# Dealing work between products and splitting y in place in a graph layer with attention and experts

**Trace summary.** One profiled execution on the slowest core, in us unless ns is written; L12 is line 12 of the kernel. 1 busy time (PEld: TensorE's weight loads), 2 busy tenths in 40 slices (PEclk: granted clock), 3 DMA queues, 4 the chain that ended last, 5 costly groups with the idle time before them and its releaser, 6 DMA issues.

```text
span 1606.6 us, 22632 instructions
## 1 busy us (share of the span) xinstructions
PE 1390.0 (87%) x7624; PEld 1170.1 (73%) x7624; DVE 950.3 (59%) x1881; ACT 437.1 (27%) x871; POOL 620.7 (39%) x560
## 2 busy tenths in 40 slices
PE   1469989859998869999969999666999999999996
PEld 1358778848778857777757777535897897897894
DVE  7966555645645368898866555595426436436431
ACT  2112011211111215565542000302324324324220
POOL 3588888888888702222211111003022122122210
PEclk9579999979999979999989999656999999999998
DMA  4320221230212230000036334407366566566531
GB/s 136 79 68 4 54 55 19 35 84 3 55 31 41 36 103 21 20 21 21 21 89 179 124 102 136 146 2 216 107 180 199 144 185 200 143 194 195 146 103 34
DMA packets 70381, 149.79 MB, mean 93 GB/s; under 512 B 19734, under 2 KB 30142, under 8 KB 70305
## 3 DMA queue, kind: packets, MB, share of 16 engines
q1 hardware_dynamic: 45400, 108.64, 21.9%
q0 software_dynamic: 22896, 38.65, 11.2%
q10 hardware_dynamic: 2009, 1.51, 0.3%
HBM read 116.19 MB, written 34.82 MB: 94 GB/s over the span
## 4 chain that ended last, share of the span: by engine, by line
PE 74%; DVE 15%; DMA 4%; issue 4%; ACT 1%; ACTq 0%; SPq 0%; POOL 0%; DVEq 0%; POOLq 0%; PEldq 0%
PE P L1252 20%; PE P L1253 20%; PE P L1254 20%; PE P L1404 6%; PE P L1511 2%; DVE s_lo L817 1%; PE P L1457 1%; DMA bq<-bqkv 1%; PE P L1317 1%; DVE hits L1154 1%; DMA yraw<-y_d 1%; DMA attn_d<-sa 1%; PE P L1277 1%; PE P L1396 1%; PE P L1331 1%
## 5 line engine op out<-in xcount | busy, mean ns | idle before, releaser
L696 POOL DMA_INDIRECT rec_d<-rec_b,place_e x320 | 405.8, 1268 | 133.3 <-issue 133.3
L1252 PE MATMUL P<-s_hi,xt_hi 128*125 128x512 f32 x480 | 205.1, 427 | 3.9 <-DVE s_lo L817 3.9
L1253 PE MATMUL P<-s_lo,xt_hi 128*125 128x512 f32 x480 | 192.6, 401 | 0.0
L1254 PE MATMUL P<-s_hi,xt_lo 128*125 128x512 f32 x480 | 192.2, 401 | 0.0
L1252 PE MATMUL P<-ex_hi,s_hi 128*128 128x392 f32 x512 | 176.5, 345 | 5.2 <-PE P L1254 5.2
L1253 PE MATMUL P<-ex_lo,s_hi 128*128 128x392 f32 x512 | 175.0, 342 | 0.0
L1254 PE MATMUL P<-ex_hi,s_lo 128*128 128x392 f32 x512 | 174.4, 341 | 0.0
L753 POOL DMA_INDIRECT out<-arow,places_tok x32 | 41.4, 1293 | 332.4 <-DVE arow L1226 323.5
L705 POOL TENSOR_TENSOR mvt<-ohd,rl_b 128x252 f32<-128x252 bf16 x104 | 64.1, 616 | 198.2 <-DVE ohd L981 198.2
L1215 DVE TENSOR_TENSOR gf<-sg,P 128x392 f32<-128x392 f32 x32 | 18.0, 563 | 200.6 <-ACT sg L631 200.6
L1076 DVE TENSOR_TENSOR s_lo<-raw,s_hi 128x512 fp32r<-128x512 f32 x192 | 121.4, 687 | 0.0
(11 more groups left out here) (258 smaller groups left out, 2733.2 us busy)
## 6 DMA issues: line engine op xcount, KB each, us to landing
raw<-wmain SPq DMA_DIRECT2D x32, 512.0 KB, 5.4
raw<-wpre SPq DMA_DIRECT2D x32, 512.0 KB, 5.5
raw<-wgate SPq DMA_DIRECT2D x32, 512.0 KB, 4.4
raw<-wpost SPq DMA_DIRECT2D x32, 512.0 KB, 4.8
rec_d<-rec_b,place_e POOLq DMA_INDIRECT x320, 2.6
attn_d<-sa SPq DMA_DIRECT2D x8, 625.0 KB
xin<-x SPq DMA_DIRECT2D x10, 448.0 KB
y_d<-ty SPq DMA_DIRECT2D x20, 224.0 KB
```

What stands on the lines that cost most here:

```text
L696: pool.indirect_dma_start(out=rec_d, out_offset=bass.IndirectOffsetOnAxis(ap=place_e[:, k:k + 1], axis=0), in_=rec_b[:, k, :].bitcast(F32) ...
L1252: mm(out, lh, rh, start=first, stop=False)
L1253: mm(out, lh, rl_, start=False, stop=False)
L1254: return mm(out, ll, rh, start=False, stop=last)
```

**Old kernel.**

| | us |
|---|---|
| median of 3 runs (1610.2 to 1614.26) | 1611.13 |
| the profiled execution, its own time | 1608.28 |
| its span, first to last instruction | 1606.6 |
| TensorE busy in matmuls | 1390.0 (87%) |
| VectorE busy | 950.3 (59%) |
| POOL busy | 620.7 (39%) |
| ScalarE busy | 437.1 (27%) |

**Task.**

```python
xn = _layernorm(x)
# graph part
c   = edge_w * rsqrt(w_out[src] * w_in[dst])          # segment sums of the weights
agg = segment_sum((xn * rsqrt(deg_out)[:, None])[src] * c[:, None], dst) * rsqrt(deg_in)[:, None]
gnn = relu(agg @ W + b)
# linear attention, 16 heads of 64, phi(t) = elu(t) + 1
q, k, v = split(xn @ W_qkv + b_qkv)
kv   = einsum('shd,shm->hmd', phi(k), v)
attn = einsum('shd,hmd->shm', phi(q), kv) / (phi(q) . sum(phi(k)) + 1e-6)
x = x + gnn + attn
# 8 experts, top 2 of a softmax router, capacity 391, SwiGLU
x = x + experts(_layernorm(x))
```

**Patch.**

- The split input `xt_hi`, `xt_lo` lies by node tile, 128 columns for 125 with one zeroed column behind, so that the y of a tile can take the place of the x of that tile. The query products take 4, 4 and 2 node tiles, 504, 504 and 252 columns for 418, 416 and 416.
- The five attention units of a pair stand between the steps of the next pair's second and third query products (`DEALT`), those of the last pair between the first steps of the next group, or of the GNN products (`TAIL`).
- A prefix product stands behind step 3 of the unit after the one that it ended.
- The second group's biases are loaded in the first group, when the v rows are evacuated.
- The adjacency is zeroed in seven pieces: four by VectorE between the last query products, three by POOL behind the `rl_b` load; VectorE waits for those three (`adj_zero`).
- The chunk groups begin at step 28 and end with tile 18, 104 in 124 steps.
- In the second half of the GNN products ScalarE writes `y_hi` from PSUM and VectorE `y_lo`; y of the first half still goes to DRAM, comes back in two loads and is split beside them (`y_high`, `y_low`). The source norm `nsc` scales `w` instead of y: ScalarE makes `w_hi` in ten passes a tile, VectorE `w_lo` in ten.
- On SP the y stores of tiles 0 to 4 stand ahead of and between the last weight loads.

The diff, cut to its core:

```diff
-QCUT = [0, 418, 834, 1250]
+QCUT = [0, 4, 8, 10]
...
+DEALT = [(1, 0), (1, 2), (1, 4), (1, 6), (2, 0)]
+TAIL = [(0, 4), (0, 6), (1, 0), (1, 2), (1, 4)]
...
-GT0 = 2
+START = 28
...
+ZEROS = 46 * BW
+YB = 8
...
-        xt_hi = at(A, [128, HC, T], FR, "xt_hi")
-        xt_lo = at(A + 40000, [128, HC, T], FR, "xt_lo")
+        xt_hi = at(A, [128, NT, HC, 128], FR, "xt_hi")
+        xt_lo = at(A + 40960, [128, NT, HC, 128], FR, "xt_lo")
...
-        SPOTS = 8 * (2 * NT - GT0)
+        SPOTS = 8 * (2 * NT - 1) - START
...
-            at_ = 8 * (n - GT0) + s
-            return [k for k in range(NGR) if n >= GT0 and k * SPOTS // NGR == at_]
+            at_ = 8 * n + s - START
+            return [k for k in range(NGR) if k * SPOTS // NGR == at_]
...
                     sp.wait_ge(at_evac, cg * 20 + 5 * j + 6)
...
-                    for c in range(2):
-                        sp.wait_ge(g_evac, it * 2 + (g * NT + c + 1))
-                        in_two(sp, y_v[:, it * 2 + c, g, :], ty[:, :], y_st[c])
-
+            sp.wait_ge(phiq_ok, 24)
+            sp.dma_start(poff[:, :], offs_d.rearrange("(o k) -> o k", o=1)).then_inc(offs_in, 16)
+            for i in range(NT):
+                sp.wait_ge(g_evac, i + 1)
+                in_two(sp, y_v[:, i, 0, :], ty[:, :], y_st[i % 2])
+                if 1 <= i <= 4:
+                    load_part(7, i - 1)
+            sp.wait_ge(lo_ok, 8 * NG)
+            for c in range(2):
+                sp.wait_ge(y_st[c], 32 * (NT // 2))
+            in_two(sp, yraw[:, :, :], y_v[:, 0:YB, 0, :], y_in[0])
+            sp.wait_ge(yl_ok, NT - YB)
+            in_two(sp, yraw[:, 0:NT - YB, :], y_v[:, YB:, 0, :], y_in[1])
             sp.wait_ge(g_evac, 2 * NT)
             sp.dma_start(bgb[:, :], bg.partition_broadcast(TT)).then_inc(bg_in, 16)
             for c in range(2):
-                sp.wait_ge(y_st[c], 32 * NT)
                 sp.wait_ge(sa_st[c], 64)
-            for j in range(NT):
-                if j >= 4:
-                    sp.wait_ge(yl_ok, j - 3)
-                in_two(sp, yraw[:, j % 4, :], yt_v[:, j, :], y_in[j % 4])
             for c in range(2):
                 in_two(sp, xt2[:, c, :], x_v[:, c, :], res_in[c])
                 in_two(sp, at2[:, c, :], att_v[:, c, :], res_in[c])
...
+            def bias_rows(cg):
+
                 for k in range(2):
                     act.dma_start(bkv[:, k, :], bqkv[cg * SC + (k + 1) * D:cg * SC + (k + 1) * D + SC].partition_broadcast(TT)).then_inc(bias_in, 16)
-                act.dma_start(bq[:, :], bqkv[cg * SC:(cg + 1) * SC].rearrange("(j p) -> p j", p=128),
-                              allow_slow_non_contiguous=True).then_inc(bias_in, 16)
+
+            act.wait_ge(bias_free, 1)
+            bias_rows(0)
+            act.dma_start(bq[:, :, :], bqkv[0:D].rearrange("(g j p) -> p g j", p=128, g=HG),
+                          allow_slow_non_contiguous=True).then_inc(bias_in, 16)
+            for cg in range(HG):
                 if cg == 0:
                     act.wait_ge(rec_zero, 32)
                 for i in range(NT):
...
-                act.wait_ge(bias_in, cg * 48 + 48)
+                if cg == 0:
+                    act.wait_ge(kv_evac, 2 * NT)
+                    act.wait_ge(bias_in, 48)
+                    bias_rows(1)
                 for q in range(3 * PAIRS):
...
+            def y_high(i):
+
+                act.wait_ge(y_in[i // YB], 32)
+                act.copy(y_hi[:, i, 0:SC], yraw[:, i % YB, :]).then_inc(yh_ok, 1)
+
+            def adj_hi(i, j):
+
+                act.activation(w_hi[:, j, :], adj[:, bass.ds(i * (NT * BW) + j * BW, TT)], ACT.Copy,
+                               scale=nsc[:, 0, j:j + 1]).then_inc(wh_ok, 1)
 
             act.wait_ge(phiq_ok, 24)
             for n in range(2 * NT):
...
-                if n >= 1:
-                    act.wait_ge(y_st[(n - 1) % 2], 32 * ((n + 1) // 2))
-                act.copy(ty[:, :], P[0:TT, n % 4, :]).then_inc(g_evac, 1)
-            act.activation(rstd[:, 0:1], ones[0:TT, 0:1], ACT.Sqrt).then_inc(act_step, 1)
-
-            act.wait_ge(adj_sum, NGR + 2)
-
-            def adj_hi(i, h):
-                act.copy(w_hi[:, 5 * h:5 * h + 5, :],
-                         adj[:, bass.ds(i * (NT * BW) + h * (5 * BW), 5 * BW)].rearrange("p (j c) -> p j c", c=BW)[:, :, 0:TT]).then_inc(wh_ok, 1)
+                if n < NT:
+                    if n >= 1:
+                        act.wait_ge(y_st[(n - 1) % 2], 32 * ((n + 1) // 2))
+                    act.copy(ty[:, :], P[0:TT, n % 4, :]).then_inc(g_evac, 1)
+                else:
+                    act.copy(y_hi[:, n - NT, SC:], P[0:TT, n % 4, :]).then_inc(yh_ok, 1)
+                    y_high(n - NT)
+                if n == 2 * NT - 2:
+                    act.wait_ge(ch_mm, NGR)
+                    act.activation(rstd[:, 0:1], ones[0:TT, 0:1], ACT.Sqrt).then_inc(act_step, 1)
+                    act.wait_ge(nrm_ok, 1)
+                    act.activation(nrm[:, :, :], nrm[:, :, :], ACT.Sqrt).then_inc(nrm_sq, 1)
+                    act.wait_ge(nsc_ok, 1)
+                    for j in range(NT):
+                        adj_hi(0, j)
+
+            def adj_hi_half(i, h, freed):
+
+                act.wait_ge(wh_free, freed)
+                for j in range(5 * h, 5 * h + 5):
+                    adj_hi(i, j)
...
-            for j in range(NT):
-                act.wait_ge(y_in[j % 4], 32 * (j // 4 + 1))
-                act.activation(y_hi[:, j, :], yraw[:, j % 4, :], ACT.Copy, scale=nsc[:, 0, j:j + 1]).then_inc(yh_ok, 1)
+                adj_hi_half(1, h, h + 1)
 
             def h2_out(i):
 
...
             pool.dma_start(rl_b[:, :, :].bitcast(F32), rec_d.rearrange("(p k) f -> p k f", p=128)).then_inc(rl_in, 16)
+            pool.wait_ge(at_mm, 20 * HG)
+            pool.wait_ge(q_evac, 12 * HG)
+            for a, b, c in ((ZEROS, 75 * BW, 0), (86 * BW, NB * BW, 0), (75 * BW, 86 * BW, 1)):
+                pool.wait_ge(sa_st[c], 64)
+                nc.gpsimd.memset(adj[:, a:b], 0.0).then_inc(adj_zero, 1)
...
+                    if cg == HG - 1 and q in (4, 5, 7, 8):
+                        k = (4, 5, 7, 8).index(q)
+                        v.memset(adj[:, k * ZEROS // 4:(k + 1) * ZEROS // 4], 0.0)
+                split_lo(cg * 3 + 3, s0_hi, s0_lo, range(4, 8))
                 attention(cg, PAIRS - 1, st)
-                split_lo(cg * 3 + 3, s0_hi, s0_lo, range(4, 8))
-                for c in range(2):
-                    dve.wait_ge(sa_st[c], cg * 32 + 32)
-                v.memset(mv[:, :], 0.0).then_inc(bias_free, 1)
-
-
-            step = NB * BW // 4
-            for k in range(4):
-                v.memset(adj[:, k * step:(k + 1) * step], 0.0)
...
+            dve.wait_ge(adj_zero, 3)
...
+            def y_low(i, h):
+
+                dve.wait_ge(yh_ok, 2 * i + (2 - h))
+                cols = slice(h * SC, (h + 1) * SC)
+                if h:
+                    v.tensor_tensor(y_lo[:, i, cols], P[0:TT, (NT + i) % 4, :], y_hi[:, i, cols].bitcast(F32), ALU.subtract).then_inc(g_evac, 1)
+                else:
+                    v.tensor_tensor(y_lo[:, i, cols], yraw[:, i % YB, :], y_hi[:, i, cols].bitcast(F32), ALU.subtract).then_inc(yl_ok, 1)
...
+                    if n > NT and j in (2, 5):
+                        y_low(n - 1 - NT, 1 if j == 2 else 0)
...
-            for j in range(NT):
-                dve.wait_ge(yh_ok, j + 1)
-                v.scalar_tensor_tensor(out=y_lo[:, j, :], in0=yraw[:, j % 4, :], scalar=nsc[:, 0, j:j + 1],
-                                       in1=y_hi[:, j, :].bitcast(F32), op0=ALU.mult, op1=ALU.subtract).then_inc(yl_ok, 1)
...
+            def adj_lo(i):
+
+                for j in range(NT):
+                    dve.wait_ge(wh_ok, i * NT + (j + 1))
+                    v.scalar_tensor_tensor(out=w_lo[:, j, :], in0=adj[:, bass.ds(i * (NT * BW) + j * BW, TT)],
+                                           scalar=nsc[:, 0, j:j + 1], in1=w_hi[:, j, :].bitcast(F32),
+                                           op0=ALU.mult, op1=ALU.subtract).then_inc(wl_ok, 1)
+
+            adj_lo(0)
+            for h in (1, 0):
+                y_low(NT - 1, h)
...
-                    for h in range(2):
-                        adj_hi_dve(it * 2 + (c + 1), h, it * 4 + (2 * c + h + 1))
-                        adj_lo(it * 2 + (c + 1), h, it * 4 + (2 * c + h + 3))
+                    adj_lo(it * 2 + (c + 1))
                     residual(it * 2 + c, c, it * 2 + (c + 1), st)
...
-            def prefix_at(u):
-
-                if u % 2 and HEADB + (u + 1) // 2 < NBLK:
-                    prefix(HEADB + (u + 1) // 2)
+            def prefix_at(u, s):
+
+                if u % 2 == 0 and s == 3 and u and HEADB + u // 2 < NBLK:
+                    prefix(HEADB + u // 2)
...
-            def attend(cg, j):
+            def last_pair(cg, i, s):
+
+                if (i, s) in TAIL:
+                    attend(cg, PAIRS - 1, (TAIL.index((i, s)),))
...
```

(55 more changed lines are left out.)

79 lines of the change are left out of this document (31 added, 48 removed).

**Predicted.** POOL's saturated scatters were taken to set the first group, with VectorE the bound in the second product; 26.1 us by the end of the products plus 19.8 at the passage gave 1562.4 profiled, 1565 median, range 1546 to 1585.

**Outcome.** The edit saved 2.4% of the run time.

The kernel with the change takes 1573.49 us (median of four runs, 1572.4 to 1575.14) against 1612.26 before: a ratio of 0.976, with a 95% interval from 0.9743 to 0.9778. That is faster by 38.8 us; 1565 was forecast, with a range from 1546 to 1585. The profiled execution took 1572.4 us, its span 1570.6 against 1606.6. The 36.0 us between the spans are the ones to be accounted for.

The account below looks back on a forecast made before the run.

Parts of the forecast that it names:

- First group: Start of the chunk groups: POOL's scatters, `rl_b` load and zeroing set VectorE's first one-hot at 568.5 us, 23.1 us earlier.
- The front, absorbed: Ahead of the first group: TensorE reaches step 28 between 550 and 567 us; up to 19 us saved is lost standing.
- From the first group to the end of the products: GNN products with chunk groups: TensorE's work 201.2 us plus 27.4 of waits, ending at 801.3, 26.1 us earlier.
- the term of 22.0 us: GNN products: today's 231.6 us less 209.6 of TensorE's work, kept as waits after the change.
- rival 2: At the groups: waits return as waits of dense groups, VectorE's passes not overlapped, 24 us, 1589 us; chance 0.06.
- The passage: From the last product step to aggregate 1: 20.8 us lost today, 1 us left, so 19.8 us saved.
- Rival 1: First group: TensorE, not POOL, sets it, as scatters end 19 us earlier; 1546 us; chance 0.07.
- Rival 3: POOL's scatters stretch by another 0.06 us each, first group 19 us later, 1584 us; chance 0.06.
- Rival 4: Dense groups: TensorE's clock falls, 11.6 us a tile, slower, up to 1669 us; chance 0.04.

**Why the prediction was right, and where it was not.**

- **First group: POOL, right.** 23.1 us were forecast, 20.8 came. The load took 4.8 us to land (4.9 forecast) and the zeroing 6.13 (6.3). What missed is the scatters: 1282 ns in the mean for 1268, so the last starts 4.4 us later, of which a shorter wait for the landing (2.00 for 3.96) gave 2.0 back.
- **The front, absorbed: right, and mis-sized.** TensorE came to step 28 at 540.4, not at 550 to 567, and stood 31 us, not up to 19. The waits of the earlier trace rows were taken as all that could go; the dealing alone was worth 38 us to TensorE, three times the 13.0 of its waits, as the run without it shows. This cost the forecast nothing, as it fell into the wait for POOL.
- **From the first group to the end of the products: the step that failed.** The prediction counted TensorE's work (130 steps and 103 groups, 201.2 us from the step behind the first group) and kept 22 us of waits, with 5.4 for VectorE in the second product: 228.6. It took 234.8 (574.95 to 809.71), 3.1 more than before, with 12 steps fewer. The waits grew to 33.6. Of the 11.6 more, 2.1 are the lower clock behind the stand (the first two steps with groups took 6.33 us, 4.25 before). The rest is spread evenly: the stretches of 16 steps lose 3.3 to 5.4 us in the first product, without low halves, and 3.9 to 5.0 in the second, but for the last. So VectorE's low halves were not the cause: from 690 to 803 us it was busy 103.9 of 113 us and still waited 8.1 for TensorE. What failed is the term of 22.0 us, carried over as a constant without asking whose waits they are. In sum they match TensorE's late starts at the groups, for nearly all of which no other engine's result was outstanding: 16.2 us at the groups with a register load and 5.8 at the others, which grew to 20.7 and 11.2. Why they grew is open. The price of rival 2 came at a quarter, 6.2 of 24 us; its mechanism did not come, since VectorE's passes still overlap (612.87 and 613.46 in the rows above, 0.59 apart for 0.67).
- **The passage: right.** 19.8 us forecast, 19.7 measured. The 1 us that was left for it came as well: from the last step to aggregate 0 it is 0.81 us and from the last matmul of aggregate 0 to aggregate 1 it is 0.69, each for 0.23 without a wait; 0.41 of it is a wait for the scaling of w (L1085).
- **Behind it** 1.4 us were lost that the prediction did not have. They lie in the aggregation: from 847.23 to 866.09 two column halves, with the matmuls between them, took 18.9 us, and the same two 17.1 before (884.77 to 901.90). The granted clock was 0.73 there from 858 to 862 us; before it was 1.00 from 894 to 902.
- **The rivals.** Rival 1 did not come, as nothing in the change shortened the scatters; the run with fewer of them shows that it would have paid. Rival 3 came at a quarter of its 19 us: the profiles of the change and of the eleven kernels made from it with all 320 scatters have means from 1281 to 1290 ns, the one profile of before 1268, so this is hardly chance, if one profile of before can say so. The Trainium skill's "GPSIMD Engine Reference" (section 1, Specifications) says that GpSimd shares its way to SBUF with VectorE and contends with VectorE's instructions that have two SBUF inputs. The clearest case here is the weighting: 0.61 us beside the addition, which reads PSUM, 0.98 beside passes with two SBUF inputs. What lengthens the scatters was not tried apart. Rival 4 did not come: the clock is 1.00 from 581 to 590 us and 0.98 over the stage.
- **The range.** The lower end is not what its three terms give: waits of 15 (12.4 us), a passage closed wholly (1) and a first group 3 us earlier are 16.4 us, 1549 and not 1546.

Sum: 2.3 (first group) + 6.1 (the groups) + 0.1 (passage) + 1.4 are 9.9 us over the 1562.4 that were forecast for the profiled execution, and 1572.4 came.

**What to carry to other kernels.**

Before adding up the waits that a change removes, look for an engine that never waits: its last instruction is a date that savings elsewhere cannot better, and they come back as a wait there (38 us of TensorE's for nothing here). And before carrying a remainder of waits into a forecast (22 us here), ask whose they are: here they match TensorE's own late starts at the groups, most of them at every fourth group, and they grew when the steps between the groups became fewer. Fewer steps between the groups was then no gain by itself: with the first group at step 16, 28, 48 or 72 the stage took 233 to 239 us. The order of a third engine's passes was worth a run: the addition ahead of the one-hots gained 14 us with three one-hot buffers, for a reason that stays open.

**What was not expected of the hardware.**

POOL and VectorE lengthened each other; in the medians the weighting went from 609 to 976 ns, the low halves from `yraw` from 680 to 1100, the weight splits from 679 to 1093, where both ran at once and VectorE read two inputs from SBUF. The timeline of the run with three buffers throughout from step 48 shows who gives way:

```profile
707.23 0.67 DVE L1045 TENSOR_TENSOR ohs<-iota,rl_b 128x500 f32<-128x500 f32 x1
...
707.40 0.97 POOL L763 TENSOR_TENSOR mvt<-ohd,rl_b 128x252 f32<-128x252 bf16 x1 [0.82 <-DVE ohd L1045]
707.82 1.10 DVE L1056 TENSOR_TENSOR y_lo<-yraw,y_hi 125x512 fp32r<-125x512 f32 x1
```

The one-hot, which started first, keeps its 0.67; the weighting, started 0.17 later, is long; the low half, started beside that, is long in turn. The Trainium skill's "SBUF — State Buffer" (section "SBUF: two separate sides") states it as a lock: who starts first holds the shared pair for the whole instruction, and the other waits. These rows agree with that.

The long stand of TensorE cost little: the granted clock was 0.56, near the lower level of 1.2 GHz, from 575 to 581 us, behind 31 us in which TensorE worked 0.37, and 1.00 from 581 to 590; the two steps with groups in between took 3.93 and 2.40 us for 1.77, so 2.8 us in all. The run with the units in a row agrees: TensorE did not stand ahead of its first group, which ran at full clock, and from there to the last step it took 235.3 us for 238.1. The run with fewer scatters cannot tell: TensorE came just as the one-hots did, but the clock fell there too (0.53 from 545 to 550 us, behind a wait of 1.61 us for the weighting), and the stage from the first one-hot on took 240.3 us.
